# A decoder layer on one core: the narrow FFN product taken from the split tile instead of the plain one

### What is the reference?

```python
logits = x_flat @ W_router.T                       # 1024 x 8
probs = jax.nn.softmax(logits, axis=-1)
topk_probs, topk_idx = jax.lax.top_k(probs, TOP_K) # 2 of 8
topk_probs = topk_probs / jnp.sum(topk_probs, axis=-1, keepdims=True)
combine = jnp.einsum('nk,nke->ne', topk_probs, jax.nn.one_hot(topk_idx, NUM_EXPERTS))
h = jnp.einsum('nd,erd->ner', x_flat, A)           # 8 experts x rank 16
hw = h * combine[:, :, None]
expert_out = jnp.einsum('ner,eor->no', hw, B) * SCALING
base_out = x_flat @ W_base.T + b_base
out = base_out + expert_out
x = _layernorm(x + out)
```

### What does the change do?

`hidden` multiplies `x2T_hi` and `x2T_lo` by the split halves `art_hi` and `art_lo`, with `split_mm`. The plain `x2T` goes away: ScalarE writes `x2T_hi` straight from PSUM, and VectorE subtracts it from PSUM to get `x2T_lo`. GpSimd splits the narrow weights once. `hidden(1)` stands behind the context product of tile 7 instead of ahead of `experts(0)`. On VectorE the output statistics of tile 0 go ahead of the routing of tile 1, and the routing of tile 2 is taken right behind the output statistics of tile 1, ahead of the statistics of the last x2 tile; steps 2 and 3 are written out instead of looped on VectorE and ScalarE.

```diff
-        x2T = at("x2T", 0, [P, KT, P], f32)
-        x2T_lo = [... for q, off in enumerate((12, 104))]
-        art_sb = at("art_sb", 108, [P, KT, ER + NE], f32)
+        x2T_lo = [... for q, off in enumerate((12, 0))]
+        art_raw = at("art_raw", 104, [P, KT, ER + NE], f32)
+        art_hi = at("art_hi", 108.25, [P, KT, ER + NE], f32r)
+        art_lo = at("art_lo", 104, [P, KT, ER + NE], f32r)
...
+            sp.wait_ge(sem["cx_split"], NT // 2)
+            sp.dma_start(art_raw[:, :, :], art).then_inc(sem["art_in"], 16)
...
-            def hidden(n):
-                pe.wait_ge(sem["xt_ok"], n + 1)
+            def hidden(n, n_par):
+                pe.wait_ge(sem["xtlo_ok"], n + 1)
...
                 for k in range(KT):
-                    mm = nc.tensor.matmul(banks[hidden_bank][:, 0:ER + NE], x2T[:, k, :], art_sb[:, k, :], start=(k == 0), stop=(k == KT - 1))
+                    mm = split_mm(banks[hidden_bank][:, 0:ER + NE], (x2T_hi[n_par][:, k, :], x2T_lo[n_par][:, k, :]),
+                                  (art_hi[:, k, :], art_lo[:, k, :]), k, KT - 1)
...
                     transpose_c1(NT - 1)
-                    hidden(1)
                 experts(n, par)
                 if isinstance(n, int) and n == 0:
                     context_product(NT - 1)
+                    hidden(1, 1)
...
-            def copy_x2T(n, into=x2_banks):
+            def round_x2T(n, par, into=x2_banks):
...
-                    mm = nc.scalar.activation(x2T[:, 4 * h:4 * h + 4, :]..., bank(into[h]), ACT.Copy)
-                mm.then_inc(sem["xt_ok"], 1)
+                    mm = nc.scalar.activation(x2T_hi[par][:, 4 * h:4 * h + 4, :]..., bank(into[h]), ACT.Copy)
+                mm.then_inc(sem["xthi_ok"], 1)
...
+            pool.wait_ge(sem["art_in"], 16)
+            nc.gpsimd.tensor_scalar(art_hi[:, :, :], art_raw[:, :, :], 1.0, 0.0, ALU.mult, ALU.add).then_inc(sem["art_hi_ok"], 1)
+            pool.wait_ge(sem["art_hi_ok"], 1)
+            nc.gpsimd.tensor_tensor(art_lo[:, :, :], art_raw[:, :, :], art_hi[:, :, :].bitcast(f32), ALU.subtract).then_inc(sem["art_ok"], 1)
...
-            def split_x2T(n, par):
-                nc.vector.tensor_copy(x2T_hi[par]..., x2T...).then_inc(sem["xthi_ok"], 1)
+            def split_x2T(n, par, source=x2_banks):
                 dve.wait_ge(sem["xthi_ok"], n + 1)
-                nc.vector.tensor_tensor(x2T_lo[par][:, :, :], x2T[:, :, :], x2T_hi[par]..., ALU.subtract).then_inc(sem["xtlo_ok"], 1)
+                for h in range(2):
+                    ks = slice(4 * h, 4 * h + 4)
+                    last = nc.vector.tensor_tensor(x2T_lo[par][:, ks, :]..., bank(source[h]), x2T_hi[par][:, ks, :]..., ALU.subtract)
+                last.then_inc(sem["xtlo_ok"], 1)
...
+            output_stats(0, 0, 0)
             route(1)
-            output_stats(0, 0, 0)
             split_hw(1)
...
             output_stats(1, 1, 0)
+            route(2)
+            output_mean(1)
+            split_hw(2)
             product_stats(7)
-            output_mean(1)
             second_mean(7)
-            with dve.Fori(1, NT // 2 - 1) as i:
+            split_x2T(3, 1)
+            output_stats(2, 0, 1)
+            output_mean(2)
+            last_step(3, 1, 1, True)
+            for i in range(2, NT // 2 - 1):
```

More of the change, by code:

```diff
@@ L108, in decoder_layer @@
         c1_sum = at("c1_sum", 191.75, [P, 2], f32)
-        x2T = at("x2T", 0, [P, KT, P], f32)
         x2T_hi = [at(f"x2T_hi{q}", 4 + 4 * q, [P, KT, P], f32r) for q in range(2)]
-        x2T_lo = [at(f"x2T_lo{q}", off, [P, KT, P], f32r) for q, off in enumerate((12, 104))]
-        art_sb = at("art_sb", 108, [P, KT, ER + NE], f32)
+        x2T_lo = [at(f"x2T_lo{q}", off, [P, KT, P], f32r) for q, off in enumerate((12, 0))]
+        art_raw = at("art_raw", 104, [P, KT, ER + NE], f32)
+        art_hi = at("art_hi", 108.25, [P, KT, ER + NE], f32r)
+        art_lo = at("art_lo", 104, [P, KT, ER + NE], f32r)
         bt_hi = at("bt_hi", 100, [P, H], f32r)
@@ L160, in decoder_layer @@
         b_mm k1 kc_ok x1c_ok t_ok r2_ok st2 mv2 ve2 rstd2 nm2 x2_ok
-        bt_in bt_hi_ok bt_ok art_in wb_hi wb_lo_even wb_lo_odd xt_mm xt_ok xthi_ok xtlo_ok h_mm rv1 rv2 rv3 re_ok
+        bt_in bt_hi_ok bt_ok art_in art_hi_ok art_ok wb_hi wb_lo_even wb_lo_odd xt_mm xthi_ok xtlo_ok h_mm rv1 rv2 rv3 re_ok
         rw1 weights comb_ok hw_ok hwt_mm hwthi_ok hwtlo_ok c_mm c_half xb_ok r3_ok st3 mv3 ve3 rstd3 nm3
@@ L436, in _ @@
             sp.wait_ge(sem["a_mm"], NT - 1)
-            sp.dma_start(art_sb[:, :, :], art).then_inc(sem["art_in"], 16)
+            sp.wait_ge(sem["cx_split"], NT // 2)
+            sp.dma_start(art_raw[:, :, :], art).then_inc(sem["art_in"], 16)
             sp.wait_ge(sem["a_half"], NT)
@@ L716, in context_product @@
                 if m == NT - 1:
-                    pe.wait_ge(sem["xt_ok"], 2)
+                    pe.wait_ge(sem["xtlo_ok"], 2)
                 for h in range(2):
@@ L729, in transpose_x2 @@
                 else:
-                    pe.wait_ge(sem["xt_ok"], n)
+                    pe.wait_ge(sem["xtlo_ok"], n)
                     into = x2_banks
@@ L736, in transpose_x2 @@
                 mm.then_inc(sem["xt_mm"], 1)
-            def hidden(n):
-                pe.wait_ge(sem["xt_ok"], n + 1)
+            def hidden(n, n_par):
+                pe.wait_ge(sem["xtlo_ok"], n + 1)
                 if isinstance(n, int) and n == 0:
-                    pe.wait_ge(sem["art_in"], 16)
+                    pe.wait_ge(sem["art_ok"], 1)
                 else:
@@ L796, in last_step @@
                 if not isinstance(n, int) or n >= 2:
-                    hidden(n)
+                    hidden(n, par)
                 base(n, par, 0)
@@ L842, in _ @@
             context_product(5)
-            hidden(0)
+            hidden(0, 0)
             context_product(6)
@@ L983, in round_wb @@
                 nc.scalar.activation(wb_hi[h][:, k], wb_raw[h][:, k], ACT.Identity).then_inc(sem["wb_hi"], 1)
-            def copy_x2T(n, into=x2_banks):
+            def round_x2T(n, par, into=x2_banks):
                 act.wait_ge(sem["xt_mm"], n + 1)
-                if not isinstance(n, int) or n >= 1:
-                    act.wait_ge(sem["h_mm"], n)
-                    act.wait_ge(sem["xtlo_ok"], n)
+                if not isinstance(n, int) or n >= 2:
+                    act.wait_ge(sem["c_mm"], n - 1)
                 for h in range(2):
-                    mm = nc.scalar.activation(x2T[:, 4 * h:4 * h + 4, :].rearrange("p k c -> p (k c)"), bank(into[h]), ACT.Copy)
-                mm.then_inc(sem["xt_ok"], 1)
+                    mm = nc.scalar.activation(x2T_hi[par][:, 4 * h:4 * h + 4, :].rearrange("p k c -> p (k c)"), bank(into[h]), ACT.Copy)
+                mm.then_inc(sem["xthi_ok"], 1)
             def exp_logits(n):
@@ L1039, in _ @@
             copy_c1T(6)
-            copy_x2T(0, first_x2_banks)
+            round_x2T(0, 0, first_x2_banks)
             round_wb(1, 0)
@@ L1051, in _ @@
             centre_c1(7)
-            copy_x2T(1)
+            round_x2T(1, 1)
             normalise_x2(5)
@@ L1056, in _ @@
             scale_product(7)
-            copy_x2T(2)
+            round_x2T(2, 0)
             normalise_out(0, 0)
             normalise_x2(6)
+            exp_logits(2)
             normalise_out(1, 1)
+            round_x2T(3, 1)
             normalise_x2(7)
+            normalise_out(2, 0)
             def last_step(n, par, more):
@@ L1065, in last_step @@
                 if more:
-                    copy_x2T(n + 1)
+                    round_x2T(n + 1, 1 - par)
                     normalise_out(n, par)
@@ L1070, in last_step @@
                 nc.scalar.activation(r3[:, par, 0:LAST_ACT], r3[:, par, 0:LAST_ACT], ACT.Identity, scale=mv[:, 0, 2:3], bias=mv[:, 0, 3:4]).then_inc(sem["o_first"], 1)
-            with act.Fori(1, NT // 2 - 1) as i:
+            last_step(3, 1, True)
+            for i in range(2, NT // 2 - 1):
                 last_step(2 * i, 0, True)
@@ L1538, in split_wb @@
                 nc.vector.tensor_tensor(wb_lo[h][:, k], wb_raw[h][:, k], wb_hi[h][:, k].bitcast(f32), ALU.subtract).then_inc(sem["wb_lo_even"], 1)
-            def split_x2T(n, par):
[L1541 to L1544, removed]
-                dve.wait_ge(sem["xthi_ok"], n + 1)
-                nc.vector.tensor_tensor(x2T_lo[par][:, :, :], x2T[:, :, :], x2T_hi[par][:, :, :].bitcast(f32), ALU.subtract).then_inc(sem["xtlo_ok"], 1)
+            def split_x2T(n, par, source=x2_banks):
+                dve.wait_ge(sem["xthi_ok"], n + 1)
+                for h in range(2):
+                    ks = slice(4 * h, 4 * h + 4)
+                    last = nc.vector.tensor_tensor(x2T_lo[par][:, ks, :].rearrange("p k c -> p (k c)"), bank(source[h]),
+                                                   x2T_hi[par][:, ks, :].bitcast(f32).rearrange("p k c -> p (k c)"), ALU.subtract)
+                last.then_inc(sem["xtlo_ok"], 1)
             def route(n):
```

(2 more changed lines are left out.)

### What does the profiler show before the change?

One profiled execution on the slowest core, in us unless ns is written; L12 is line 12 of the kernel. 1 busy time (PEld: TensorE's weight loads), 2 busy tenths in 40 slices (PEclk: granted clock), 3 DMA queues, 4 the chain that ended last, 5 costly groups with the idle time before them and its releaser, 6 DMA issues.

```text
span 718.7 us, 11825 instructions
## 1 busy us (share of the span) xinstructions
PE 703.8 (98%) x3511; PEld 527.7 (73%) x3511; DVE 466.2 (65%) x833; ACT 426.5 (59%) x919; POOL 280.9 (39%) x206
## 2 busy tenths in 40 slices
PE   6999999999999999999999999999999999999996
PEld 5778668677686686686776866766767777888885
DVE  5887566466575574575655745557688679865574
ACT  5458668677685686776866867854467672311111
POOL 6572250171162153134135059836644834211120
PEclk9999999999999999999999999999999999999999
DMA  8757436426436335444543375745825332231101
GB/s 283 198 172 227 111 83 200 126 72 202 109 90 196 91 106 167 119 119 107 173 110 88 110 233 145 245 162 171 289 88 176 111 125 89 89 117 58 59 30 59
DMA packets 55732, 98.97 MB, mean 138 GB/s; under 512 B 10896, under 2 KB 21520, under 8 KB 54800
## 3 DMA queue, kind: packets, MB, share of 16 engines
q1 hardware_dynamic: 55408, 98.13, 44.3%
q10 hardware_dynamic: 288, 0.39, 0.2%
HBM read 56.41 MB, written 16.65 MB: 102 GB/s over the span
## 4 chain that ended last, share of the span: by engine, by line
PE 91%; issue 3%; DVE 3%; DMA 1%; ACT 0%; SPq 0%; POOL 0%; ACTq 0%; POOLq 0%; DVEq 0%
PE bank L469 58%; PE bank L595 8%; PE bank L565 8%; PE bank L609 8%; PE bank L720 4%; PE bank L746 2%; PE bank L521 1%; PE bank L735 1%; DMA kp<-k_lo 1%; DMA big_raw<-in_xT 1%; PE bank L705 1%; DVE c_raw L1376 0%; DVE m_col L1406 0%; DVE st L1480 0%; PE bank L583 0%
## 5 line engine op out<-in xcount | busy, mean ns | idle before, releaser
L878 ACT ACTIVATE probs<-bank 128x512 f32<-128x512 f32 x256 | 152.1, 596 | 119.4 <-PE bank L595 116.0
L1406 DVE TENSOR_REDUCE m_col<-bank 128x1 f32<-128x512 f32 x256 | 172.9, 687 | 77.1 <-PE bank L565 76.3
L883 ACT ACTIVATE bank<-bank,m_col 128x512 f32<-128x512 f32 x256 | 169.2, 661 | 17.7 <-DVE m_col L1406 16.1
L469 PE MATMUL bank<-big_hi,w_hi 128*128 128x512 f32 x384 | 156.9, 409 | 6.0 <-DVE big_lo L1301 5.5
L469 PE MATMUL bank<-big_lo,w_hi 128*128 128x512 f32 x384 | 152.6, 397 | 0.0
L469 PE MATMUL bank<-big_hi,w_lo 128*128 128x512 f32 x384 | 151.1, 393 | 0.0
L565 PE MATMUL bank<-kp,qp 96*128 96x512 f32 x256 | 101.5, 396 | 0.7 <-ACT bank L883 0.6
L595 PE MATMUL bank<-qp,kp 98*128 98x512 f32 x256 | 101.0, 398 | 0.0
L469 PEld LDWEIGHTS bank<-big_hi,w_hi 128*128 128x128 f32 x384 | 73.3, 191 | 25.8 <-DVE big_lo L1301 6.5
L469 PEld LDWEIGHTS bank<-big_hi,w_lo 128*128 128x128 f32 x384 | 72.8, 190 | 17.1
L469 PEld LDWEIGHTS bank<-big_lo,w_hi 128*128 128x128 f32 x384 | 73.4, 191 | 14.5
(11 more groups left out here) (141 smaller groups left out, 1108.2 us busy)
## 6 DMA issues: line engine op xcount, KB each, us to landing
w_raw<-in_wqkv SPq DMA_DIRECT2D x7, 1536.0 KB, 9.0
c_raw<-in_ctx SPq DMA_DIRECT2D x16, 512.0 KB, 3.9
qp<-q_hi SPq DMA_DIRECT2D x128, 64.0 KB, 2.0
kp<-k_hi SPq DMA_DIRECT2D x124, 64.0 KB, 2.0
big_raw<-in_xT SPq DMA_DIRECT2D x16, 256.0 KB, 5.9
qp<-q_lo SPq DMA_DIRECT2D x64, 64.0 KB, 2.0
c_scratch<-c_q SPq DMA_DIRECT2D x16, 256.0 KB, 2.2
r_all<-r_scratch SPq DMA_DIRECT2D x64, 64.0 KB, 2.0
```

The lines of the kernel that those rows point to most:

```text
L469: mm = nc.tensor.matmul(dst, lhs[a], rhs[b], start=(k == 0 and n == 0) if first is None else False, stop=(k == last_k and n == 2))
L878: nc.scalar.activation(probs[:, j, t, :], bank(ST0 + i % 2), ACT.Exp).then_inc(sem["exp_ok"], 1)
L883: nc.scalar.activation(bank(max_bank(s, n)), bank(max_bank(s, n)), ACT.Exp, bias=m_col[:, n:n + 1], accum_out=l_col[:, 1 - par, n:n + 1]). ...
L1406: nc.vector.reduce_max(m_col[:, n:n + 1], bank(max_bank(s, n)), AX, negate=True).then_inc(sem["rowmax"], 1)
```

### How fast was the old version?

| | before |
|---|---|
| median of 3 runs (lowest to highest) | 720.46 us (719.86 to 721.45) |
| the profiled execution: its time, its span | 720.5 us, 718.7 us |
| mean granted TensorE clock | 0.998 |
| TensorE matmuls | 703.8 us busy (98%), 3511 |
| TensorE weight loads | 527.7 us (73%), 3511 |
| VectorE | 466.2 us (65%), 833 |
| ScalarE | 426.5 us (59%), 919 |
| GpSimd | 280.9 us (39%), 206 |
| chain that ended last: TensorE, issue, VectorE | 91%, 3%, 3% |

### Faster or slower?

Change in run time: +0.91%.

The changed kernel takes 727.65 us in the median of six runs (725.98 to 728.39), against 720.96 us (719.86 to 722.26) for the kernel before beside it: 1.0091 times as long, 95% interval 1.0079 to 1.0104, or about 6.6 us slower. The profiled executions differ by 5.5 us (span 724.2 against 718.7 us), at the same mean granted TensorE clock (0.999 and 0.998).

A forecast was written before the change was run, and what follows sets the result against it. The prediction took TensorE to bound the FFN part. From 720.5 us it added 7.6 us for the narrow passes and took off 1.4 us for the lost routing wait: 726.7 us, range 717.2 to 729.5.

The forecast's parts named there:

- slower was the likely side: Whole kernel: chances 0.68 slower, 0.05 same, 0.27 faster, against 720.5 us before.
- TensorE bounds the part and what its stream gains reaches the end: FFN part: the chain of waits runs on TensorE almost without a break, so its gains or losses reach the end nearly whole.
- Loads, not columns, set the pace of a narrow pass: Narrow product: loading 128x128 weights, about 107 ns behind a fixed part, holds each 136-column pass at 110 to 119 ns.
- The size: 116 ns a pass, 0.95 us a tile, 7.6 us: Narrow product: 24 passes at 0.116 us make 2.8 us a tile, 0.95 us more than now, 7.6 us over eight tiles.
- The 70 ns put for the streaming of 136 columns: Narrow product, strongest opposing case: loads hide, a pass costs 70 ns, 1.68 us a tile, 717.7 us; chance of faster 0.27.
- The 1.40 us wait for the routing of tile 2 goes: TensorE in the FFN part: the earlier routing should remove its one wait of this stretch, 1.40 us.
- The later low half is covered by other TensorE work, and GpSimd's two new passes have slack: VectorE's subtraction (1.2 us quiet, 3.3 at worst) moves ahead of the narrow product, covered; GpSimd's narrow-weight passes have slack; no cost.

### Why the time came out near the prediction: the loads hold the narrow passes

The time came out at 727.65 us, where 726.7 us was forecast (range 717.2 to 729.5) and slower was the likely side. The main cause of the measured outcome is the narrow product: 24 one-pass products a tile instead of 16 recorded passes, each held by the load of its own 128 weight columns at 112 ns. That makes 2.65 us of 1.85 us, 0.81 us in each steady tile and 6.5 us in eight. With nothing but the plain narrow product put back (of the high halves alone), the kernel took 720.2 us, level with the one before.

- **TensorE bounds the part and what its stream gains reaches the end.** Right: 0.81 us a tile over eight tiles is 6.5 us, and in the profiled executions the changed kernel took 6.36 us more from the first transposes of x2, where the FFN work begins, to the end. That the whole time rose by 6.6 us (interval 1.0079 to 1.0104) is no second proof, as two other things are in it, told at the end of this part.
- **Loads, not columns, set the pace of a narrow pass.** Right, and the step on which the sign hung. It was read from loads that show 189 ns for 128 columns and 109 ns for 32. With 72 instead of 136 columns streamed in two passes of three, the four steady tiles took 63.87 us against 63.82; with 64 instead of 128 weight columns loaded in 15 of 24 passes, the narrow product fell to 1.91 us and the kernel took 721.5 us. The Trainium skill, "TensorE: Matmul & The Clock Gate", section "LDWEIGHTS (loading the stationary operand)", puts a load at its columns over 1.2 in ns, 107 for 128 columns; by that rule, the trace's 112 ns spacing agrees. By the section "Weight-path perf modes — Fast Weight Load (FWL) and DoubleRow" of the same page of the Trainium skill, fast weight load is on when there are 128 weights of a type other than FP32; here a bfloat16 load of the same shape shows 98 ns and the split float32 one 192 ns, so the trace agrees with that too.
- **The size: 116 ns a pass, 0.95 us a tile, 7.6 us.** Too large by 1.1 us. (24 times 116 ns is 0.93 us more a tile and 7.5 in eight; rounding made it 7.6.) 116 ns was chosen inside an estimate of 110 to 119 ns; the passes came at 112 ns, 0.81 us a tile, 6.5 us. The 70 ns put for the streaming of 136 columns was too high as well: with half loads the passes start 60 ns apart.
- **The 1.40 us wait for the routing of tile 2 goes.** Right: that stretch was 1.6 us shorter in the version with the plain narrow product (15.11 against 16.68 us).
- **The later low half is covered by other TensorE work, and GpSimd's two new passes have slack.** This step failed. GpSimd's split of the narrow weights (1.10 and 2.84 us) fell on two VectorE subtractions that read two SBUF operands, and they took 4.38 instead of 1.28 us; the residual sum and the first low half queued behind them, and TensorE waited 1.1 us. GpSimd itself had slack; what it ran beside had none. With these two subtractions moved behind the low half the wait was gone. That they would not have delayed it unstretched is worked out and not run: the stretch, 3.1 us, is longer than the wait. The Trainium skill, "SBUF — State Buffer", section "Who interferes with whom", says that a VectorE instruction with two SBUF inputs contends with a GpSimd instruction that reads SBUF; the rows agree.
- **The narrow product of tile 1 behind the last context product: not priced at all.** Before, it filled TensorE while ScalarE made the last `c1T`, the transposed input of that product. Behind that product it fills nothing, and TensorE waited 0.3 us there. With the subtractions reordered, the wait for the low half vanished and this one grew to 0.9 us; with the plain product as well, to 1.7 us at 720.07 us. So the two waits stand one behind the other: curing the first alone took 1.0 us off the FFN part of the changed kernel, and only 0.2 us off that with the plain product.

The forecast took 1.4 us off and gave nothing back; the measured waits cancel (1.4 us away, 1.1 and 0.3 us new). That error and the oversized pass, 1.4 against 1.1 us, nearly offset, and so the total is closer than its terms. That is luck.

Two things more are in the median that the forecast did not have. The FFN part began 0.9 us earlier in the changed kernel's profile than before, and 6.36 less 0.9 is the 5.5 us between the profiled executions. And four of the six executions, with a mean granted clock of 0.995 instead of 0.999, took about 2 us more. None of these four was traced. The one trace with 0.995 is that of the version that streams 72 columns in two passes of three: there the granted clock was 0.50 from 588 to 590 us, the 1.2 GHz level, after TensorE had stood 1.1 us for the first low half and had run the first narrow product, and the first stretch of the FFN took 1.65 us more. That the four executions lost their 2 us in the same way is likely, and not shown. Why the clock fell stays open. Of the ten executions with that wait and 24 fully loaded passes in the order of the changed kernel, seven had 0.995. Of the others none had it: four with GpSimd's split earlier and the same wait, ten each with the plain product and with the half loads and the same wait, and fourteen without the wait.

Not tried: the narrow product of tile 1 in its old place with the rest of the change kept. It would not be free there, as it now reads the low half of tile 1. VectorE wrote that at 601.3 to 602.5 us, while TensorE had reached the old place, behind the transposes for the last `c1T`, at 601.2 us; the low half would have to be made earlier as well.

### What carries over to other kernels?

Before a narrow product is split into one-pass products, count passes times the larger of stream and load, as each pass loads its own weights. Here three passes of 136 columns (336 ns) lost to a plain float32 product recorded as two (231 ns). Read the load time from the difference of two load shapes in the trace, not from the length of one, which holds a fixed part. Before an instruction is moved, look at what wait it was filling where it stood. And look at the granted clock of every execution, not only of the profiled one: a median can rest on executions that the profile doesn't show.

### What did the runs show of the hardware?

- A split float32 load of 128 columns holds its pass for about 112 ns and one of 64 for no more than 60 to 70 ns (spacings of the passes), though the rows show 188 to 192 and 135 to 137 ns for one. A load of split weights shows the length of a plain float32 one (188 to 192 against 190 ns). Bfloat16 passes that load 128 columns each start 57 ns apart.
- Under the load's time the columns are free: three passes with 408 columns and three with 280 both took 0.34 us.
- The granted clock can fall to 0.50 for a few microseconds in the middle of busy work: 0.50 from 588 to 590 us in the version that streams fewer columns, behind a wait of 1.1 us, where a context product took about 4.8 instead of 3.45 us.
- GpSimd's two passes over SBUF stretched two VectorE subtractions with two SBUF operands from 1.28 to 4.38 us. A subtraction with one operand in PSUM was not stretched: the low half of tile 1 took 1.28 us beside GpSimd's correction of tile 7 (VectorE first, then GpSimd, changed kernel). Before, with both operands in SBUF, the slowest low half took 3.26 us instead of 1.23, beside a GpSimd pass from 603.0 to 605.6 us (third row, kernel before):

```profile
601.25 1.28 DVE L1554 TENSOR_TENSOR x2T_lo<-bank,x2T_hi 128x512 fp32r<-128x512 f32 x2
```

```profile
600.62 2.40 POOL L1213 TENSOR_TENSOR x1s<-x1s,corr 128x1024 f32<-128x1024 f32 x1
```

```profile
603.45 3.25 DVE L1546 TENSOR_TENSOR x2T_lo<-x2T,x2T_hi 128x1024 fp32r<-128x1024 f32 x1
```
